# Unread products on TensorE in front of two layer norms of a two-block decoder kernel

## The chip, the cores and the metric

The kernel runs on one core of a Trainium2 chip. It is one program in which five engines work side by side and meet at semaphores: TensorE (PE; the load of its stationary operand is PEld), VectorE (DVE), ScalarE (ACT), GpSimd (POOL) and SyncE (SP, which issues the DMAs). The metric is the device time of one execution in microseconds (us), as a median of several runs.

## The reference

Four sequences of 512 tokens with 128 features (`x`) and four contexts of 77 tokens pass through two decoder blocks with residuals. Each part reads a layer norm of `x` over the 128 features.

```python
x = x + _L0_attn_ref(_layernorm(x), ...)         # test-time training: gated MLP, two Muon steps
x = x + _L0_xattn_ref(_layernorm(x), ctx, ...)   # 16 heads of 8, 77 keys
x = x + _L0_ffn_ref(_layernorm(x), w_up, w_down) # ternary weights, 128 -> 512 -> 128
x = x + _L1_attn_ref(_layernorm(x), ...)         # 16 heads, values of 64, 512 keys
x = x + _L1_xattn_ref(ctx, _layernorm(x), ...)   # 8 heads of 64, 589 keys
x = x + _L1_ffn_ref(_layernorm(x), ...)          # causal attention, then 8 experts, top 2

def _layernorm(x, axis=-1, eps=1e-05):
    m = jnp.mean(x, axis=axis, keepdims=True)
    v = jnp.var(x, axis=axis, keepdims=True)
    return (x - m) / jnp.sqrt(v + eps)

def _L0_ffn_ref(x, w_up, w_down):                # both products go through this
    def _ternary_linear(x, w):
        ...
        rms = jnp.sqrt(jnp.sum(x * x, axis=-1, keepdims=True)) / jnp.sqrt(jnp.asarray(d, x.dtype))
        x_norm = x / (rms + EPS)
        return jnp.einsum('bsd,fd->bsf', x_norm, w_q)
    h = jax.nn.gelu(_ternary_linear(x, w_up), approximate=False)
    return _ternary_linear(h, w_down)
```

## The kernel before, in words

All weights stand in SBUF. The first part (test-time training) is done for all four sequences together and ends at about 458 us of the span; from there a loop over the four sequences ("batches" 0 to 3) does the other five parts one after the other, each over four tiles of 128 tokens (`QT` = 4, `P` = 128). Each engine has its own list of instructions, written out by hand in the order in which it runs, and waits at semaphores for the others.

PSUM has eight banks of 512 float32 columns. `bank(k)` names one of them. The places in the list of TensorE around the change are these.

- The cross attention ends with its output projection (L1208) into bank 6. VectorE adds it to `X` (L1929).
- The feed-forward begins with the layer norm: VectorE takes statistics (L213, L216, L223), GpSimd raises the variance to the power -1/2 (L233), VectorE writes the normalised rows `YN` (L228) one tile at a time and raises `batch_ln_done` for each. TensorE waits for them in `turn_tiles` (L1109), which transposes them into bank 7; ScalarE copies that to `YT` (L1580). `turn_rows` is `turn_tiles` and then the wait for this copy.
- Then come the up-projections (L1215, four products into banks 0 to 3). ScalarE applies the gelu (L1598), scaled by a factor per row (`root`) that VectorE and GpSimd have worked out from `YN` meanwhile (L1935 to L1941, L914). TensorE transposes the results (L1221, banks 4 and 5), ScalarE copies them (L1601), and the down-projections (L1226) go to bank 6.
- VectorE adds these to `X` (L1954), and the layer norm of the self attention follows in the same way, with its transposes again at L1109. Then come the projections to keys (L1232) and queries (L1233). ScalarE adds the bias (L1605, L1607), VectorE applies the leaky step (L1960) and splits each result into a rounded part and a rest (L1912, L1914, the tile `PARTS`). TensorE picks heads out of these (L351, L353, with the selections `PICKK` and `PICKQ`), works out values in between (L1239, L1241) and begins the scores (L377).

Two kinds of product appear. With float32 operands one product of 512 columns is two instructions in the profile (`f32 x2`). Tiles declared float32r (`ident_r`, `max_T`, `PARTS`, the selections) are multiplied in one instruction; the profile prints their type as f32 also. `max_T` (128 x 512) holds row maxima of the cross attention, `ident_r` the identity.

The kernel has other layer norms of the same form, in front of the cross attention, the second cross attention, the causal attention and the experts.

Of the kernel before, what the change touches and what calls it, by code (L numbers as in the profile page):

```python
# [35 lines left out]
def decoder_kernel(nc, x, ctx_1024, qkv_w, qkv_b, qn_scale, qn_bias, kn_scale, kn_bias, ttt_gate, ttt_val,  # L36
# [4 lines left out]
    with stack:  # L41
        def sb(name, shape, dt=F32):
            return stack.enter_context(nc.sbuf_tensor(name, shape, dt))
# [22 lines left out]
        max_T = sb("max_T", [P, SEQ], F32R)  # L66
# [54 lines left out]
        ident_r = sb("ident_r", [P, P], F32R)  # L121
# [72 lines left out]
        def bank(i, n=512):  # L194
            return PSUM[:, i, 0:n]
# [732 lines left out]
        def _(pe):  # L928
            T = nc.tensor
# [48 lines left out]
            with pe.Fori(0, STEPS) as step:  # L978
# [10 lines left out]
                for t in range(TILES):  # L989
                    n, par = step * TILES + t, t % 2  # L990
# [62 lines left out]
                for i in range(3):  # L1053
                    pe.wait_ge(s_Ms, (step * 3 + 1) * 3 + i + 1)
                    T.matmul(bank((0, 1, 6)[i]), nM[i], nx[i], start=True, stop=True).then_inc(s_XN, 1)
                    for m in range(M):
                        last = T.matmul(PSUM[:, 3 + i, m * P:(m + 1) * P], nx[i][:, m * P:(m + 1) * P], nM[i],
                                        start=True, stop=True)
# [46 lines left out]
            def turn_tiles(src, norm=None):  # L1105
                for j in range(QT):
                    if norm is not None:
                        pe.wait_ge(n_b.done, QT * (norm - 1) + (j + 1))
                    last = T.transpose(PSUM[:, 7, j * P:(j + 1) * P], src[:, j, :], ident[:, :])  # L1109
                last.then_inc(s_bT, 1)  # L1110


            def project_context(n):
                pe.wait_ge(s_ctx, n + 1)
                pe.wait_ge(s_b_qs, n + 1)
                T.matmul(bank(7, CTX), W0T[:, 1, :], CT[:, :], start=True, stop=True).then_inc(s_b_k, 1)
                T.matmul(PSUM[0:CTX, 6, 0:P], CT[:, :], W0T[:, 2, :], start=True, stop=True).then_inc(s_b_v, 1)
# [26 lines left out]
            turn_first(0, 1)  # L1144
            project_queries(0)
            project_context(0)
            for t in range(QT):
                first_scores(0, t)
            for b in range(BATCH):
# [3 lines left out]
                def turn_rows(src):  # L1153

                    turn_tiles(src, b * NLN + next(lns))
                    pe.wait_ge(s_bTs, b * NTR + next(trs))
# [33 lines left out]
                for j in range(4):  # L1190
                    pe.wait_ge(s_x_exp, X0 + b * 4 + max(j + 1, 3))
                    for g in range(GROUPS):
                        last = T.matmul(PSUM[g * LANE:(g + 1) * LANE, 4 + j, :], VP[0:CTX, 0, 4 * g + j, :], PT0[j][:, g, :],
                                        start=True, stop=True)
# [12 lines left out]
                for t in range(QT):  # L1207
                    last = T.matmul(PSUM[:, 6, t * P:(t + 1) * P], Qraw[:, t * P:(t + 1) * P], W0T[:, 3, :],  # L1208
                                    start=True, stop=True)
                last.then_inc(s_b_o, 1)  # L1210


                turn_rows(YN)
                for t in range(QT):
                    T.matmul(bank(t), YT[:, t * P:(t + 1) * P], upT[:, :], start=True, stop=True).then_inc(s_c_u, 1)  # L1215
# [7 lines left out]
                for t in range(QT):  # L1223
                    pe.wait_ge(s_c_Ts, b * QT + t + 1)
                    for m in range(M):
                        last = T.matmul(PSUM[:, 6, t * P:(t + 1) * P], HTC[:, t, m * P:(m + 1) * P], downT[:, m, :],  # L1226
                                        start=(m == 0), stop=(m == M - 1))
                last.then_inc(s_c_o, 1)


                turn_rows(YN)
                T.matmul(bank(1), WcT[:, P:2 * P], YT[:, :], start=True, stop=True).then_inc(s_d_q, 1)  # L1232
                T.matmul(bank(0), WcT[:, 0:P], YT[:, :], start=True, stop=True).then_inc(s_d_q, 1)  # L1233
# [107 lines left out]
                for i in range(UNITS + 2):  # L1341
# [4 lines left out]
                    k = i - 2  # L1346
# [54 lines left out]
                for t in range(QT):  # L1401
                    last = T.matmul(PSUM[:, 6, t * E:(t + 1) * E], YT[:, t * P:(t + 1) * P], gateW[:, :],
                                    start=True, stop=True)
# [26 lines left out]
                for t in range(QT):  # L1430
                    last = T.matmul(PSUM[:, 6, t * P:(t + 1) * P], combT[:, t * P:(t + 1) * P], b2r[:, :],
                                    start=True, stop=True)
                last.then_inc(s_f_b2, 1)
                for e in range(1, E):
                    if e + 1 < E:
                        up(e + 1)
                    if b + 1 < BATCH:
                        if e == 3:
                            turn_first(b + 1, b * NLN + next(lns))
                        if e == 4:  # L1440
                            project_queries(b + 1)
                        if e == 5:
                            project_context(b + 1)
                        if e == 7:
                            pe.wait_ge(s_f_hs, (b + 1) * E * M)
                            first_scores(b + 1, 0)
                    down(e)
# [680 lines left out]
```

## Time and profile before

| what | value |
|---|---|
| median of 3 runs | 2180.7 us (2179.98 to 2181.07) |
| profiled execution | 2183.8 us, its span 2182.1 us |
| mean granted clock of TensorE over the span | 0.919 of full |
| TensorE busy | 1860.4 us (85%), 10313 instructions |
| VectorE, ScalarE, GpSimd busy | 1041.6 us (48%), 890.9 us (41%), 466.4 us (21%) |
| chain of work that ended last, by engine | PE 65%, issue 10%, DVE 8%, ACT 6%, POOL 5% |

The span is the time from the first to the last instruction of the profiled execution. The granted clock is the share of TensorE's clock pulses that the chip let through: 1.00 or 0.50 at any time, a number between them for a stretch that holds both. A busy engine is one that has an instruction under way; a TensorE at half clock is as busy as one at full clock, and gets half as much done.

### The profile page before, as it was taken

How to read it: one execution, taken by the hardware profiler on the slowest of the kernel's cores; microseconds unless marked ns; L12 is line 12 of the kernel's file. 1: busy time of each engine (PE TensorE's matmuls, PEld its weight loads, DVE VectorE, ACT ScalarE, POOL GpSimd, SP SyncE). 2: the span in 40 equal slices, each digit the busy share in tenths (PEclk: the TensorE clock that was granted, in tenths of full speed). 3: DMA queues.
4: the chain of work that ended last, by engine and by line, in shares of the span. 5: the costliest groups of instructions: out<-in, count | busy, mean ns of one | idle time of the engine just before them, and what ended most of it. 6: DMA issues, size and time to landing. Idle time of an engine off the chain costs nothing.

```text
span 2182.1 us, 26879 instructions
## 1 busy us (share of the span) xinstructions
PE 1860.4 (85%) x10313; PEld 1085.1 (50%) x10313; DVE 1041.6 (48%) x2106; ACT 890.9 (41%) x1422; POOL 466.4 (21%) x555
## 2 busy tenths in 40 slices
PE   4698898977998988879898897898988978989788
PEld 3344644634454555544555564445554743555556
DVE  5575475544643353456333534463335255533442
ACT  2222222223535453345353633452635425535443
POOL 2475275300330021003300300042003001500020
PEclk8799999978999999989999998799999988999999
DMA  7000000000000000000000000000000000000000
GB/s 195 1 1 0 0 0 0 1 0 1 0 2 0 1 1 1 6 0 1 1 1 1 1 1 5 0 1 1 1 1 1 1 6 0 1 1 1 1 1 6
DMA packets 18259, 13.26 MB, mean 6 GB/s; under 512 B 7643, under 2 KB 14783, under 8 KB 18143
## 3 DMA queue, kind: packets, MB, share of 16 engines
q1 hardware_dynamic: 17951, 11.65, 1.9%
q8 instruction: 78, 1.28, 0.2%
q14 instruction: 38, 0.31, 0.0%
q10 hardware_dynamic: 192, 0.02, 0.0%
HBM read 10.55 MB, written 1.05 MB: 5 GB/s over the span
## 4 chain that ended last, share of the span: by engine, by line
PE 65%; issue 10%; DVE 8%; ACT 6%; POOL 5%; POOLq 5%; DVEq 1%; DMA 0%; SPq 0%; ACTq 0%
PE PSUM L1252 6%; PE PSUM L1418 5%; PE PSUM L1410 5%; PE PSUM L1296 5%; PE PSUM L421 4%; PE PSUM L1320 3%; PE PSUM L377 3%; PE PSUM L434 3%; POOLq L860 2%; PE PSUM L1383 2%; PE PSUM L1306 2%; POOLq L858 2%; POOL OTA L862 2%; POOL OTA L857 2%; PE PSUM L399 2%
## 5 line engine op out<-in xcount | busy, mean ns | idle before, releaser
L568 DVE TENSOR_REDUCE negmax<-PSUM 128x2 f32<-128x1024 f32 (+3 forms) x256 | 257.6, 1020 | 111.4 <-PE PSUM L383 63.8
L550 ACT ACTIVATE PTA<-PSUM 128x1024 f32<-128x1024 f32 (+1 forms) x224 | 214.4, 964 | 127.6 <-PE PSUM L421 119.0
L233 POOL TENSOR_TENSOR rstd<-var,neg_half 128x4 f32<-128x4 f32 (+1 forms) x33 | 33.5, 1015 | 974.3 <-DVE var L223 920.8
L2004 DVE TENSOR_REDUCE nmax<-PSUM 128x1 f32<-128x589 f32 x128 | 98.7, 771 | 177.0 <-PE PSUM L1297 177.0
L1252 PE MATMUL PSUM<-PTA,VA 128*64 128x512 f32 x512 | 145.7, 647 | 4.8 <-ACT OTA L529 2.2
L1665 ACT ACTIVATE PTA<-PSUM,V 128x512 f32<-128x512 f32 x128 | 88.1, 689 | 132.3 <-PE PSUM L1410 129.4
L1296 PE MATMUL PSUM<-KMA,QXA 128*128 128x512 f32 x256 | 136.4, 615 | 5.7 <-ACT VA L1624 3.1
L421 PE MATMUL PSUM<-QSTACK,KSTACK 64*128 64x512 f32 (+3 forms) x512 | 111.2, 454 | 21.9 <-DVE negmax L568 7.2
L1410 PE MATMUL PSUM<-YT,W 128*128 128x512 f32 x256 | 123.4, 630 | 0.0
L1418 PEld LDWEIGHTS PSUM<-W,PTA 128*128 128x128 f32 x1024 | 118.2, 192 | 10.0 <-issue 9.9
L1418 PE MATMUL PSUM<-W,PTA 128*128 128x128 f32 x1024 | 119.7, 275 | 0.0
L377 PE MATMUL PSUM<-KSTACK,QSTACK 64*128 64x512 f32 (+3 forms) x512 | 103.5, 407 | 11.0 <-ACT QSTACK L518 4.5
L1631 ACT ACTIVATE PB<-PSUM,nmax 128x589 f32<-128x589 f32 x88 | 66.4, 755 | 85.5 <-DVE nmax L2004 85.5
L2077 DVE SCALAR_TENSOR_TENSOR Y<-PSUM,comb,Y 128x128 f32<-128x128 f32 x128 | 36.0, 343 | 133.3 <-PE PSUM L1418 133.0
L421 PEld LDWEIGHTS PSUM<-QSTACK,KSTACK 64*128 64x128 f32 x512 | 46.7, 190 | 100.6 <-ACT PTA L550 52.5
L1320 PE MATMUL PSUM<-PTA,VA 128*64 128x512 f32 (+1 forms) x320 | 77.5, 604 | 4.9 <-ACT PTA L1639 4.9
L524 ACT ACTIVATE QSTACK<-PSUM 32x512 fp32r<-32x512 f32 (+1 forms) x96 | 56.9, 592 | 59.3 <-PE PSUM L399 58.9
L1297 PEld LDWEIGHTS PSUM<-KMA,QXA 128*128 128x128 f32 x256 | 48.7, 190 | 61.5 <-issue 61.5
L1410 PEld LDWEIGHTS PSUM<-YT,W 128*128 128x128 f32 x256 | 49.8, 204 | 53.3 <-issue 52.6
L1639 ACT ACTIVATE PTA<-PSUM 128x512 f32<-128x512 f32 x128 | 75.5, 590 | 1.3 <-PE PSUM L1309 0.8
L1580 ACT ACTIVATE YT<-PSUM 128x512 f32<-128x512 f32 x16 | 9.6, 598 | 152.0 <-PE PSUM L1109 152.0
L634 POOL TENSOR_TENSOR QXA<-PTA 128x1024 f32<-128x1024 f32 x16 | 37.8, 2362 | 153.4 <-ACT PTA L550 153.4
(412 smaller groups left out, 3779.9 us busy)
## 6 DMA issues: line engine op xcount, KB each, us to landing
W<-in_L_ffn_W_dram SPq DMA_DIRECT2D x1, 2048.0 KB
out_dram<-X SPq DMA_DIRECT2D x4, 256.0 KB, 2.3
PTA<-in_L_attn_Wc_dram SPq DMA_DIRECT2D x1, 640.0 KB
PTA<-in_L_attn_Wo_dram SPq DMA_DIRECT2D x1, 512.0 KB
Wkv<-in_L_xattn_Wkv_dram SPq DMA_DIRECT2D x1, 512.0 KB
KMA<-in_L_attn_ttt_proj_dram SPq DMA_DIRECT2D x1, 256.0 KB
QXA<-in_L_ffn_w_up_dram SPq DMA_DIRECT2D x1, 256.0 KB
QXA<-in_L_ffn_w_down_dram SPq DMA_DIRECT2D x1, 256.0 KB
```

Of the source, the lines that this page charges most:

```text
L377: last = T.matmul(PSUM[:, k + e, at:at + w], QSTACK[rows, s, t * P:(t + 1) * P], KSTACK[rows, s, 0:w], start=True, stop=not a.causal)
L421: last = T.matmul(PSUM[:, a.scoresT_bank(k) + e, at:at + w], KSTACK[rows, s, c * P:(c + 1) * P], QSTACK[rows, s, a.first(c):SEQ], start=Tr ...
L550: A.activation(probs, PSUM[:, at:at + 2, 0:probs.shape[2]], ACT.Exp).then_inc(m_exp, 1)
L568: last = Vv.tensor_reduce(negmax[:, s % 2, t, :], PSUM[:, k:k + 2, at:at + a.width(t)], AX.X, ALU.max, negate=True)
L1252: last = T.matmul(PSUM[e * VD:(e + 1) * VD, 6, :], V1[:, c, h * VD:(h + 1) * VD], full.probsT(s, c)[:, e, :], start=(c == 0), stop=(c == Q ...
L1296: T.matmul(bank(sb_), QX[:, h // 2, t * P:(t + 1) * P], KM8[:, h, 0:SEQ], start=True, stop=True)
L1320: last = T.matmul(PSUM[e * XD:(e + 1) * XD, 6, :], VX[0:rows, c, h * XD:(h + 1) * XD], PTe[0:rows, h % 3, c, :], start=(c == 0), stop=(c = ...
L1410: T.matmul(bank(m), W1[:, e, m * P:(m + 1) * P], YT[:, :], start=True, stop=True).then_inc(s_f_h, 1)
L1418: last = T.matmul(PSUM[:, 4 + e % 2, t * P:(t + 1) * P], HE[:, e % 2, m, t * P:(t + 1) * P], W2[:, e, m, :], start=(m == 0), stop=(m == M ...
L1639: A.activation(PTe[:, h % 3, 0:4, t * P:(t + 1) * P], bank(4 + k % 2).rearrange("p (c q) -> p c q", c=4), ACT.Copy).then_inc(s_moved, 1)
L1665: A.activation(HE[:, e % 2, m, :], bank(m), ACT.Relu, bias=V[:, B1C + e * M + m:B1C + e * M + m + 1])\
L2004: Vv.tensor_reduce(nmax[:, 0, i % 3:i % 3 + 1], PSF[:, at:at + XK], AX.X, ALU.max, negate=True).then_inc(s_max, 1)
```

## The change

A helper issues `n` products of `ident_r` and `max_T` into bank `k`. Nothing reads what they write, and they raise no semaphore. It is called with 14 in front of the feed-forward's layer norm and with 13 in front of the self attention's, both into bank 5, once in each batch; the other layer norms have no such call.

```diff
@@ -1110,6 +1110,10 @@
                 last.then_inc(s_bT, 1)
 
 
+            def keep_streaming(k, n):
+                for _ in range(n):
+                    T.matmul(bank(k), ident_r[:, :], max_T[:, :], start=True, stop=True)
+
             def project_context(n):
                 pe.wait_ge(s_ctx, n + 1)
                 pe.wait_ge(s_b_qs, n + 1)
@@ -1210,6 +1214,7 @@
                 last.then_inc(s_b_o, 1)
 
 
+                keep_streaming(5, 14)
                 turn_rows(YN)
                 for t in range(QT):
                     T.matmul(bank(t), YT[:, t * P:(t + 1) * P], upT[:, :], start=True, stop=True).then_inc(s_c_u, 1)
@@ -1228,6 +1233,7 @@
                 last.then_inc(s_c_o, 1)
 
 
+                keep_streaming(5, 13)
                 turn_rows(YN)
                 T.matmul(bank(1), WcT[:, P:2 * P], YT[:, :], start=True, stop=True).then_inc(s_d_q, 1)
                 T.matmul(bank(0), WcT[:, 0:P], YT[:, :], start=True, stop=True).then_inc(s_d_q, 1)
```

On TensorE the place in front of the feed-forward reads as follows with the change, with the semaphore that each row waits for (lines behind the helper are four or more higher than before, so that L1212 is L1208 of before, and L1220 is L1215):

```order
L1212 MATMUL PSUM<-W0T,QXA 128x128 [waits dgu_ready__x0_turned_stored]
L1212 MATMUL PSUM<-W0T,QXA 128x128 x3
L1115 MATMUL PSUM<-max_T,ident_r 128x512 x14
L1109 MATMUL PSUM<-ident,YN 128x128 [waits batch_ln_done] x4
L1220 MATMUL PSUM<-upT,YT 128x512 [waits rows_T_ready]
```

The 14 products stand between the output projection and the transposes, without a wait of their own; the order of all other rows is as before, on this engine and on the others. In front of the self attention (L1231 is L1226 of before, L1238 and L1239 are L1232 and L1233) it reads:

```order
L1231 MATMUL PSUM<-downT,PTA 128x128 x3
L1115 MATMUL PSUM<-max_T,ident_r 128x512 x13
L1109 MATMUL PSUM<-ident,YN 128x128 [waits batch_ln_done] x4
L1238 MATMUL PSUM<-YT,WcT 128x512 [waits rows_T_ready]
L1239 MATMUL PSUM<-YT,WcT 128x512
```

The 13 products have come in between the last down-projection and the transposes.

## Rows read from the trace of the kernel before

**Rows 1.** The page, part 1: busy time of each engine, share, instructions.
```profile
PE 1860.4 (85%) x10313; PEld 1085.1 (50%) x10313; DVE 1041.6 (48%) x2106; ACT 890.9 (41%) x1422; POOL 466.4 (21%) x555
```

**Rows 2.** Timeline, batch 0, feed-forward: start, duration, instruction, [idle before, releaser].
```profile
498.68 1.16 PE L1208 MATMUL PSUM<-W0T,QXA 128*128 128x128 f32 x8 [0.69 <-ACT QXA L1591]
...
503.73 1.24 PE L1109 MATMUL PSUM<-ident,YN 128*128 128x128 f32 x4 [3.89 <-DVE YN L228]
...
505.65 5.48 PE L1215 MATMUL PSUM<-upT,YT 128*128 128x512 f32 x8 [0.69 <-ACT YT L1580]
...
506.89 0.18 DVE L1941 RECIPROCAL root<-root 128x4 f32<-128x4 f32 x1
...
507.81 1.28 ACT L1598 ACT_TABLE_LOAD   x1 [2.21 <-PE PSUM L1215]
...
511.17 0.69 ACT L1598 ACTIVATE VA<-PSUM,root 128x512 f32<-128x512 f32 x1 [0.17 <-PE PSUM L1215]
```

**Rows 3.** Timeline, batch 0, self attention, TensorE alone.
```profile
521.77 1.24 PE L1109 MATMUL PSUM<-ident,YN 128*128 128x128 f32 x4 [4.59 <-DVE YN L228]
...
523.70 2.07 PE L1232 MATMUL PSUM<-YT,WcT 128*128 128x512 f32 x2 [0.69 <-ACT YT L1580]
...
535.60 0.51 PE L377 MATMUL PSUM<-KSTACK,QSTACK 64*128 64x512 f32 x2
```

**Rows 4.** Timeline, batch 1, both places, TensorE alone.
```profile
930.06 6.60 PE L1215 MATMUL PSUM<-upT,YT 128*128 128x512 f32 x8 [0.69 <-ACT YT L1580]
...
948.97 2.07 PE L1232 MATMUL PSUM<-YT,WcT 128*128 128x512 f32 x2 [0.69 <-ACT YT L1580]
...
954.40 0.40 PE L351 MATMUL PSUM<-PARTS,PICKK 128*128 128x512 f32 x1
954.63 0.40 PE L353 MATMUL PSUM<-PARTS,PICKK 128*128 128x512 f32 x1
...
956.74 1.02 PE L1239 MATMUL PSUM<-WcT,YT 128*128 128x512 f32 x2
...
959.61 0.50 PE L377 MATMUL PSUM<-KSTACK,QSTACK 64*128 64x512 f32 x2
```

**Rows 5.** Stretches, batch 0: length, busy time by engine, granted clock (PEclk), DMA.
```profile
core 0: us, PE busy (x) PEld busy (x) DVE busy (x) ACT busy (x) POOL busy (x), PEclk, DMA share, GB/s
499.84:502.44 2.60, 0.00 (x0) 0.00 (x0) 2.11 (x10) 0.00 (x0) 0.16 (x1) 1.00 0.00 0
502.44:505.65 3.21, 1.24 (x4) 0.73 (x4) 2.05 (x12) 0.60 (x1) 0.90 (x2) 0.50 0.00 0
...
517.18:519.51 2.33, 0.00 (x1) 0.00 (x0) 2.14 (x10) 0.00 (x0) 0.00 (x0) 1.00 0.00 0
519.51:523.70 4.19, 1.25 (x5) 0.73 (x5) 1.64 (x9) 0.60 (x1) 1.01 (x1) 0.50 0.01 2
523.70:533.16 9.46, 8.38 (x13) 4.16 (x14) 3.53 (x6) 3.09 (x4) 0.00 (x0) 0.50 0.00 0
533.16:553.64 20.48, 19.57 (x60) 9.16 (x58) 12.21 (x16) 11.65 (x15) 0.00 (x0) 1.00 0.00 1
```

**Rows 6.** Stretches, batch 1, self attention, columns as in rows 5.
```profile
942.71:946.17 3.46, 0.00 (x0) 0.00 (x0) 2.54 (x13) 0.00 (x0) 0.58 (x1) 1.00 0.01 2
...
948.97:952.99 4.02, 3.77 (x4) 1.16 (x4) 1.12 (x2) 0.90 (x2) 0.00 (x0) 0.50 0.00 0
```

**Rows 7.** Stretches elsewhere with an idle TensorE or transposes alone, columns as in rows 5.
```profile
251.33:253.47 2.14, 0.00 (x1) 0.00 (x0) 1.38 (x2) 1.09 (x2) 0.70 (x1) 1.00 0.00 0
253.47:256.74 3.27, 3.27 (x16) 2.12 (x16) 0.22 (x1) 1.45 (x3) 3.12 (x3) 1.00 0.00 0
256.74:258.72 1.98, 0.01 (x2) 0.00 (x1) 1.90 (x4) 0.24 (x1) 1.84 (x3) 1.00 0.00 0
...
260.10:263.50 3.40, 3.40 (x8) 1.70 (x7) 1.54 (x3) 0.60 (x1) 3.12 (x3) 0.50 0.00 0
918.54:923.08 4.54, 3.11 (x24) 2.23 (x20) 2.62 (x9) 0.60 (x1) 0.00 (x0) 1.00 0.02 4
```

## The prediction, made before the changed kernel was run

> **What bounds the kernel now.** I read the page first [rows 1]: TensorE has work in 85% of the span, and the next engine, VectorE, in 48%, so time is won by keeping TensorE supplied or by running it faster. Its granted clock is the second thing to see: it stands at one of two levels, in full (1.00, 2.4 GHz) or at half (0.50, 1.2 GHz), and the mean of 0.919 in the table above says that half is granted for about a sixth of the span.
>
> Then the timeline of batch 0 around the two places of the change [rows 2, 3]. The feed-forward's layer norm leaves TensorE idle for 3.89 us, from the end of the output projection (L1208, to 499.84) to the first transpose (L1109, 503.73); VectorE and GpSimd work in between. After 1.24 us of transposes and 0.69 us of waiting for ScalarE's copy come the up-projections (L1215). The self attention's layer norm leaves 4.59 us (to 521.77), again 1.24 us of transposes, a short wait, and the q and k projections (L1232, L1233).
>
> The table of stretches says what the clock does there [rows 5]. It is granted in full for the first 2.60 us of the idle stretch of the feed-forward (499.84 to 502.44), and is at 0.50 from then on, so that the up-projections begin at half speed. In front of the self attention the same: 1.00 until 519.51, then 0.50 through the projections and the key and query picks, up to 533.16. In batch 1 the fall in front of the self attention comes 3.46 us into the idle stretch and the projections run at 0.50 again [rows 6]. All eight places (two in each of four batches) fall before the projections begin.
>
> **The change part by part.** It adds 4 x 27 = 108 products of 128x512 on TensorE, and nothing on any other engine; no semaphore is waited for or raised by them. Bank 5 has been read for the last time before each group, so nothing waits for its space.
>
> *Their own price.* The trace has the same kind of product, one pass over 512 columns with 128 rows, in the key picks: L351 at 954.40 and L353 at 954.63 start 0.23 us apart at full clock [rows 4]. So 14 take 3.2 us and 13 take 3.0 us. They lie in idle stretches of 3.89 and 4.59 us, in which the vector norm is on the path: they end about 0.7 and 1.6 us before the transposes become ready, and cost nothing. What hides them is the norm itself; if the clock were already at half when they begin they would not fit (a rival, below).
>
> *What a kept clock is worth in the feed-forward.* In batch 0 ScalarE's table load starts at 507.81, when the first product of L1215 is out, and the four gelus end at 511.17 + 0.69 = 511.86 [rows 2]. At full clock a pair of passes takes 1.02 us as in L1239 [rows 4], against 2.07 in L1232 [rows 3], so the first product would be out 1.05 us earlier, at 506.8. But the gelu also needs the row scale, which VectorE finishes at 506.89 + 0.18 = 507.07. The scale is then late next: the table load comes 0.7 us earlier instead of 1.05. The wait of 0.17 us in front of the last gelu goes too. Gain 0.9 us. In batch 1 all of L1215 runs at half clock and takes 6.60 instead of 5.48 us [rows 2, 4], and the last gelu waits for it: gain 0.9 + 1.1 = 2.0 us. Batches 2 and 3 repeat them in the same view (5.27 and 6.60 us). If all four keep the clock: 2 x (0.9 + 2.0) = 5.8 us.
>
> *What it is worth in the self attention.* From the start of L1232 to the first scores (L377) batch 0 takes 535.60 - 523.70 = 11.90 us, all of it at half clock up to 533.16, and batch 1 takes 959.61 - 948.97 = 10.64 us, in which only L1232 and L1233 run at half clock [rows 3, 4, 6]. With these at full clock too the first pair is out 1.05 us earlier and VectorE's split of the keys starts earlier by as much: 9.59 us. Gains 2.3 and 1.05 us; batches 2 and 3 repeat them (11.74 and 10.63 us). If all four keep the clock: 6.7 us. Behind it TensorE works without a pause up to 552.74 [rows 5], so that the gain is passed on.
>
> *Does the clock stay?* This the trace does not show for a stretch filled in this way; I bound it from both sides by what TensorE does between the products' end and the projections. Below, nothing is kept: 0 us; above, all eight places: 12.5 us. In the feed-forward about 0.7 us of idle time is left, then four transposes spread over 1.24 us, then 0.69 us idle. In the self attention it is 1.6 us, the transposes and 0.69 us. The nearest rows [rows 7]: a stretch of 4.54 us with nothing but the transposes of L1200 and L1204, in which TensorE is idle for 1.43 us in pieces, is granted 1.00 to its end. An idle stretch of 2.14 us between dense products kept the clock; one of 1.98 us, 3.3 us later, was followed by a fall at 260.1. The feed-forward, with two rests of 0.7 us and transposes between them, is nearest to the row of transposes, which held; the self attention, with 1.6 + 0.69 us of rest, is nearest to the two idle stretches, of which one held and one, the shorter, did not. I take three of four places kept in the feed-forward (4.35 us) and one of four in the self attention (1.7 us).
>
> The trace thus shows that transposes alone held the full clock for 4.54 us. The Trainium skill says the opposite in "TensorE: Matmul & The Clock Gate", section "Part 4: PE-mode transpose": transposes do not count as activity for the clock. By that the feed-forward's quiet stretch would be 0.7 + 1.24 + 0.69 = 2.6 us, longer than the one that held, and the sum near zero instead of 6 us; the row speaks against it, though its transposes are denser than these.
>
> **Sum.** 4.35 + 1.7 = 6.0 us. The profiled execution took 2183.8 us (a span of 2182.1 and 1.7 around it), 3.1 us above the median of the runs, 2180.7. Off the profiled one that is 2177.8; off the median 2174.7, which I forecast.
>
> **The rivals.**
> *Both hold everywhere.* Then all of 12.5 us comes: 2168.2. For it: the products leave at most 1.6 us idle in one piece. Against it: 1.6 and 0.69 us with only four transposes between them resemble the idle stretch of 1.98 us after which it fell.
> *The clock falls all the same (no change).* The fall is then put off by about the 3 us of the products. In batch 0 it came 2.60 us into the idle stretch, and would come at 502.9 + 2.6 = 505.5, just before L1215. What remains are places where the fall lands a little into the projections, 0 to 0.4 us each, so 0 to 3 us in all: 2179 as a middle. The rule on transposes (previous part) would have this outcome. For it: all eight places fall now. Against: the row of transposes at full clock.
> *The products meet half the clock (slower).* At half clock a pass takes twice as long (2.07 against 1.02), so 14 products take 6.4 us and hold the transposes back by 6.4 - 3.9 = 2.5 us, and 13 take 6.0 and hold back 1.4 us. All eight places: 4 x (2.5 + 1.4) = 15.6 us, 2196.3; it decides from two feed-forward places on (5.0 us, 2185.7). Against it: the clock stood at 1.00 when the idle stretch began in all that I read [rows 5, 6]. For it: a fall that comes late may last into the down-projection L1226 and so to the next group of products.
>
> **How the numbers follow.** Forecast 0.53, both hold 0.15, falls all the same 0.24, slower 0.08. A measurement of this kernel can tell 0.2% (4.4 us) from no change. The forecast's own spread is about 3 us either way, since it stands for three or four places kept of eight; 4.4 us need three of them, so I count 0.45 of its 0.53 as faster and the rest as no change. Faster: 0.45 + 0.15 = 0.60. No change: 0.24 + 0.08 = 0.32. Slower: 0.08. The range reaches from all places kept (2168) to just above no gain (2181.5): it leaves out the slower case and some of the ends.
>
> **What would show it.** In the profile of the changed kernel: 14 and 13 products 0.23 us apart that end before the layer norm's last step, idle stretches in front of L1109 of about 0.7 and 1.6 us, transposes that start no later after the norm than before, and a granted clock of 1.00 at the start of the up-projections in most batches, with L1215 at about 3.6 us. In the self attention I expect 0.50 at L1232 in most batches. The forecast is wrong if L1215 begins at 0.50 everywhere (too high a gain), if the q and k projections also begin at 1.00 everywhere (too low), or if the products are some 0.46 us apart and the transposes wait for them.

## The result, and the profile after

The changed kernel takes 2195.22 us (median of 8 runs, 2192.41 to 2196.26) against 2181.41 us of the kernel before (2179.98 to 2182.78): a ratio of 1.0061 with a 95% interval of 1.005 to 1.0072. It is 13.8 us slower, where 6 us of gain were forecast, and above the top of the forecast's range, 2181.5. Timed again with the later kernels it takes 2204.69 us (2191.64 to 2216.88); there the ratio is 1.0116 (1.0082 to 1.0151).

The page of the changed kernel answers to [rows 1]:

```profile
span 2191.0 us, 27095 instructions
...
PE 1892.3 (86%) x10421; PEld 1105.6 (50%) x10421; DVE 1041.2 (48%) x2106; ACT 891.1 (41%) x1422; POOL 466.5 (21%) x555
```

108 products more, and 31.9 us more of busy TensorE, of which the products themselves explain 25 (108 x 0.23). The mean granted clock is 0.921, a little above the 0.919 of before. So the clock was kept better on the whole, and the kernel is slower all the same.

At the two places the products cost what they were priced at. The timeline of batch 0 answers to [rows 2, 3]; columns are start, duration, instruction, and the idle time before it:

```profile
497.82 1.16 PE L1212 MATMUL PSUM<-W0T,QXA 128*128 128x128 f32 x8 [0.69 <-ACT QXA L1597]
...
498.74 3.44 PE L1115 MATMUL PSUM<-max_T,ident_r 128*128 128x512 f32 x14
...
502.88 1.10 PE L1109 MATMUL PSUM<-ident,YN 128*128 128x128 f32 x4 [0.70 <-DVE YN L228]
...
504.66 3.70 PE L1220 MATMUL PSUM<-upT,YT 128*128 128x512 f32 x8 [0.69 <-ACT YT L1586]
...
505.87 1.28 ACT L1604 ACT_TABLE_LOAD   x1 [1.26 <-PE PSUM L1220]
506.04 0.18 DVE L1947 RECIPROCAL root<-root 128x4 f32<-128x4 f32 x1
...
514.67 3.21 PE L1115 MATMUL PSUM<-max_T,ident_r 128*128 128x512 f32 x13
...
519.50 1.10 PE L1109 MATMUL PSUM<-ident,YN 128*128 128x128 f32 x4 [1.62 <-DVE YN L228]
...
521.28 1.78 PE L1238 MATMUL PSUM<-YT,WcT 128*128 128x512 f32 x2 [0.69 <-ACT YT L1586]
```

The 14 products take 3.44 us, rests of 0.70 and 1.62 us are left in front of the transposes, and the up-projections (L1220) take 3.70 us where L1215 took 5.48. The stretches of the same batch answer to [rows 5]; the seventh number is the granted clock:

```profile
498.98:502.88 3.90, 3.20 (x16) 2.29 (x14) 2.52 (x12) 0.00 (x0) 1.01 (x1) 1.00 0.00 0
502.88:504.66 1.78, 1.09 (x4) 0.55 (x5) 1.63 (x11) 0.60 (x1) 0.00 (x0) 1.00 0.00 0
504.66:508.20 3.54, 3.54 (x9) 1.57 (x10) 0.68 (x5) 2.32 (x3) 1.01 (x1) 1.00 0.00 0
...
518.00:521.28 3.28, 1.10 (x4) 0.56 (x4) 1.11 (x4) 0.60 (x1) 1.01 (x1) 1.00 0.01 2
...
521.61:525.02 3.41, 3.16 (x4) 0.67 (x2) 1.12 (x2) 0.90 (x2) 0.00 (x0) 0.50 0.00 0
```

In this batch the clock is held through the norm and the up-projections. In front of the self attention it falls after all, but 0.3 us into the projections (521.6) and not 4 us ahead of them.

The loss is far behind. The two profiled executions, whose spans differ by 8.9 us, show most of it. I cut each batch at the first instruction of six lines of before (L1208, L1232, L399, L1264, and from L397 to L1402 for the causal attention) and added up the four batches; "rest" is the span less the four columns:

| kernel, profiled execution | feed-forward | projections | paired self attention | causal attention | rest | span |
|---|---|---|---|---|---|---|
| before | 101.7 | 119.0 | 341.6 | 207.9 | 1411.9 | 2182.1 |
| changed | 95.8 | 120.7 | 346.2 | 215.6 | 1412.7 | 2191.0 |
| 14 alone (below) | 97.6 | 122.9 | 353.9 | 223.6 | 1414.0 | 2212.0 |
| 14 alone, later start | 93.9 | 125.1 | 341.5 | 204.3 | 1407.4 | 2172.2 |
| 16 and 18, later start | 93.1 | 118.7 | 336.2 | 206.3 | 1410.4 | 2164.7 |

In the changed kernel the feed-forwards gain 5.9 us and the projections lose 1.7; the paired attention loses 4.6 and the causal attention 7.7, and neither holds any instruction that was changed. These are the four paired attentions of the changed kernel, as stretches:

```profile
550.14:635.39 85.25, 81.14 (x500) 40.49 (x501) 48.16 (x61) 47.65 (x57) 35.56 (x16) 0.94 0.00 1
972.41:1061.00 88.59, 84.41 (x501) 41.77 (x501) 48.15 (x61) 47.67 (x57) 37.27 (x16) 0.90 0.00 1
1405.88:1494.48 88.60, 84.42 (x501) 41.73 (x501) 48.15 (x61) 47.66 (x57) 37.25 (x16) 0.90 0.00 1
1838.62:1922.38 83.76, 79.47 (x501) 39.92 (x501) 48.17 (x61) 47.65 (x57) 35.59 (x16) 0.96 0.00 1
```

The same instructions take 83.8, 85.3 or 88.6 us, and the clock goes with it: 0.96, 0.94, 0.90. In the kernel before all four take 85.3 to 85.6 us at 0.94. Where the clock goes in batch 1 the timeline of TensorE shows:

```profile
1045.39 1.95 PE L434 MATMUL PSUM<-ones_col,PB 128*128 128x1 f32 x16
1047.27 0.80 PE L421 MATMUL PSUM<-QSTACK,KSTACK 64*128 64x512 f32 x2
1047.99 1.97 PE L1258 MATMUL PSUM<-PTA,VA 128*64 128x512 f32 x4
...
1050.75 1.08 PE L1258 MATMUL PSUM<-PTA,VA 128*64 128x512 f32 x4
...
1055.56 1.95 PE L434 MATMUL PSUM<-ones_col,QXA 128*128 128x1 f32 x16
1057.43 1.94 PE L1258 MATMUL PSUM<-PTA,VA 128*64 128x512 f32 x4
1059.16 1.91 PE L444 MATMUL PSUM<-ident,rinv 128*64 128x128 f32 x16
```

Behind L434, sixteen instructions of a single column each (eight float32 products), the value products (L1258) take 1.97 and 1.94 us instead of 1.08: twice the clock has fallen there, though these rows show no wait in front of the fall. In the kernel before, the same rows in the same batch:

```profile
1050.69 1.95 PE L434 MATMUL PSUM<-ones_col,PB 128*128 128x1 f32 x16
...
1053.01 1.08 PE L1252 MATMUL PSUM<-PTA,VA 128*64 128x512 f32 x4
...
1059.64 1.95 PE L434 MATMUL PSUM<-ones_col,QXA 128*128 128x1 f32 x16
1061.51 1.08 PE L1252 MATMUL PSUM<-PTA,VA 128*64 128x512 f32 x4
1062.42 1.04 PE L444 MATMUL PSUM<-ident,rinv 128*64 128x128 f32 x16
```

Nothing falls: the granted clock is 1.00 from 1040.78 to 1063.39. The same work at another instant keeps the clock in one run and loses it in the other.

### The profile page after: what moved, and what is told of

Same layout as the page of the kernel before. It is cut to its first block, busy times and chain, and to the rows that moved or that the text cites. A ratio compares the mean times of both kernels' runs of the same rounds, so it can differ in the third digit from the quotient of the medians.

```text
span 2191.0 us, 27095 instructions
## 1 busy us (share of the span) xinstructions
PE 1892.3 (86%) x10421; PEld 1105.6 (50%) x10421; DVE 1041.2 (48%) x2106; ACT 891.1 (41%) x1422; POOL 466.5 (21%) x555
## 4 chain that ended last, share of the span: by engine, by line
PE 65%; issue 10%; DVE 8%; ACT 6%; POOL 5%; POOLq 5%; DVEq 1%; DMA 0%; SPq 0%; ACTq 0%
PE PSUM L1258 6%; PE PSUM L1424 5%; PE PSUM L1416 5%; PE PSUM L1302 5%; PE PSUM L421 4%; PE PSUM L1326 3%; PE PSUM L377 3%; PE PSUM L434 3%; POOLq L860 2%; PE PSUM L1389 2%; PE PSUM L1312 2%; POOLq L858 2%; POOL OTA L862 2%; POOL OTA L857 2%; PE PSUM L399 2%
## 5 line engine op out<-in xcount | busy, mean ns | idle before, releaser
L1258 PE MATMUL PSUM<-PTA,VA 128*64 128x512 f32 x512 | 148.7, 659 | 4.5 <-ACT OTA L529 1.8
L1637 ACT ACTIVATE PB<-PSUM,nmax 128x589 f32<-128x589 f32 x88 | 66.4, 755 | 85.5 <-DVE nmax L2010 85.5
```

The costliest lines, as they stand in the source:

```text
L1258: last = T.matmul(PSUM[e * VD:(e + 1) * VD, 6, :], V1[:, c, h * VD:(h + 1) * VD], full.probsT(s, c)[:, e, :], start=(c == 0), stop=(c == Q ...
```

## The experiments

Theory A says that a stage's time depends on where it begins against the chip's own changes of the clock, and that the change lost by moving the attentions to worse places. Theory B adds that these instants are not tied to the program's start, so that executions of one kernel may differ. Theory C, the rival, says that the products cost by their load, wherever they stand.

**before_again and after_again**: both kernels unchanged, for a second trace.

> The kernel before once more, for a second trace. Theory A (the falls of the clock are placed by where the program stands when it pauses, and stay put from run to run): the same stretches at half clock as in the first trace, within 1 us, span 2179 to 2184. Theory B (the falls move freely from one execution to the next): stretches at half clock shifted by up to 3 us, single ones come or go, but the span still within 2179 to 2184, since nearly all of them follow long pauses that hold a fall however it is placed.

> The changed kernel once more, for a second trace. In the first one the feed-forwards gained 5.9 us, and 12 us were lost in the paired self attention (batches 1 and 2, 3.3 and 3.1 us) and the causal attention (batches 1 and 2, 3.0 and 4.8 us), where half clock was granted for 17 and 16 us instead of 10 and 7 or 2. Theory A: the same batches lose again, by the same amounts within 0.5 us, span 2190 to 2195. Theory B: other batches lose, and the sum varies by several us from run to run.

The kernel before repeats itself: a span of 2180.6 us, and each stage within 0.06 us of the first trace. The changed kernel does not: its span is 2202.9 us (2204.65 us of device time). Now the paired attention takes 83.77, 88.52, 88.63 and 88.54 us, and the causal one 52.63, 55.97, 55.83 and 55.88 us, so that batch 3, which was quick in the first trace, is slow, and batch 0 has changed its form. This is theory B for the changed kernel, against A's "same batches"; what stays is that each stage takes one of a few times.

**ff_only and sa_only**: one call each.

```diff
-                keep_streaming(5, 13)        # ff_only
...
-                keep_streaming(5, 14)        # sa_only
```

> Only the 14 products in front of the feed-forward's norm. Theory A (alignment: what is lost lies far behind the products, in the two attentions, and depends on how far the program was shifted): the feed-forward gains about 5 us as in the changed kernel, the attentions lose another amount, between 0 and 12 us; total 2175 to 2190, not half of the changed kernel's loss. Theory C (each group of products costs by its own load, whatever the shift): about half the loss, 2188.

> Only the 13 products in front of the self attention's norm. Theory A: the projections gain at most 2 us, the attentions behind lose between 0 and 12 us depending on the shift: 2178 to 2192. Theory C (load): about half the loss of the changed kernel, 2188, and the sum of the two single parts' losses is the whole loss of 13.8 us.

ff_only takes 2215.65 us (2213.8 to 2216.44), 1.015 of before (1.0131 to 1.017): half of the change costs more than twice as much as all of it. The feed-forwards gain 4.1 us, and the attentions lose 12.4 and 15.7; both are slow in every batch, as this stretch of the paired one and the causal one behind it show:

```profile
983.27:1071.72 88.45, 84.27 (x500) 41.69 (x501) 48.17 (x61) 47.55 (x57) 37.06 (x16) 0.91 0.00 1
...
1216.98:1272.98 56.00, 45.78 (x420) 26.79 (x418) 30.16 (x65) 29.43 (x39) 18.73 (x67) 0.85 0.01 1
```

It is more than theory A's range allowed (up to 2190), but against C's sum of parts. sa_only takes 2182.40 and 2182.42 us in two executions and 2216.78 to 2217.13 us in four: one program, two times 34 us apart, and nothing between. The same load in every execution can't do that. Nor does the upper time need the products: the kernel before took 2216.9 to 2217.7 us in three of its 51 later executions. No trace shows an upper one; that of sa_only (of a 2182.40 us execution) has the attentions of the kernel before, within 0.1 us.

**ff_only_late3, both_late3 and before_late11**: the paired attention starts later, by unread statistics on VectorE.

```diff
                     dve.wait_ge(s_d_vx, b * 8 + n + 1)
+                    for i in range(3 * (n == 7)):
+                        Vv.bn_stats(st[:, i, :], YN[:, i, :])
```

(With eleven of them a drain stands behind each four, and they use four slots in turn.)

> The kernel with the 14 feed-forward products alone (2215.65 us) and, in each batch, three extra statistics instructions on VectorE (0.65 us in all, results unread) in front of the last value tile of the self attention, so that the paired attention starts 0.65 us later. Theory A (alignment): the traces so far show two times for the same paired attention, 85.2 to 85.6 and 88.4 to 88.6 us, and for the causal attention 51.1 to 53.0 and 55.8 to 56.0, set by where the stage begins against the changes of the clock; 0.65 us more moves both to the quicker one, so that added idle work makes the kernel some 30 us faster: 2180 to 2190. Theory C (the products cost by their load): 4 x 0.65 = 2.6 us slower, 2218.

> The changed kernel with the same 0.65 us of extra VectorE work in each batch. Theory A: the paired and the causal attention come back to 85.5 and 51 to 53 us in most batches, and with the gain of the feed-forward kept the total is 2178 to 2188, below the changed kernel (2192 to 2205). Theory C: 2.6 us above the changed kernel.

> The kernel before, without any products, with eleven such statistics instructions in each batch, about 2.8 us. Theory A: this start is one at which the paired and the causal attention are slow, so that 11 us of extra work cost far more than 11: in batch 0 the paired attention takes 88.5 + 2.8, the causal one 55.9; total 2205 to 2230. Theory C, or no effect of the place: 4 x 2.8 = 11 us, 2193.

ff_only_late3 takes 2176.05 us (2173.91 to 2185.7; ratio to before 0.9986, 0.9973 to 0.9999); four of its twelve executions took 2185 to 2186 us. The median lies a little below theory A's 2180 to 2190. Each batch does 0.64 us more, the start of L399 in batch 0 moves from 549.79 to 550.43, and the kernel is 39.6 us quicker than without it. The same two stages as above:

```profile
974.00:1059.31 85.31, 81.01 (x501) 40.52 (x501) 48.17 (x61) 47.58 (x57) 35.59 (x16) 0.94 0.00 1
...
1203.60:1254.66 51.06, 40.48 (x419) 23.57 (x417) 30.27 (x65) 29.20 (x39) 18.78 (x67) 0.98 0.00 1
```

All four paired attentions take 85.3 to 85.5 us and all four causal ones 51.1. The products stand where they stood, so C has no way to this result. both_late3 takes 2177.73 us (2174.95 to 2203.19; 1.0007, 0.9982 to 1.0031), below the changed kernel by 17 to 27 us. before_late11, with no product in it, takes 2207.51 us (2199.31 to 2208.36; 1.0118, 1.0103 to 1.0133): 25 us for some 10 us of extra work (eleven instructions, 2.57 us in each batch). I had named batch 0's paired attention as the slow one; in its trace (a 2199.31 us execution) it is batch 2's, with 88.55, and the causal one behind it with 55.89; the other three paired ones take 83.7 to 84.4. So the places can be made bad without products, but which batch meets one I could not tell ahead.

**ff_only_late1**: one such instruction, 0.22 us, in place of three.

> The 14 feed-forward products alone, and one extra statistics instruction (0.22 us) in each batch where three of them (0.65 us) took the time from 2215.65 to 2176. Theory A with the place as cause: the paired attention begins 0.22 us later, which the traces so far still show as slow in three batches of four; 2205 to 2218, so that the first third of the extra work brings little and the rest everything. If the effect of the extra work were gradual: 2202.

2207.09 us (2190.48 to 2208.69; 1.0094, 1.0063 to 1.0125). The paired attention stays at 88.5 us in all four batches, and the causal one at 55.8 to 56.0 in three. Batch 0's paired attention:

```profile
550.48:639.03 88.55, 84.38 (x501) 41.67 (x501) 48.18 (x61) 47.59 (x57) 37.19 (x16) 0.90 0.00 1
```

The effect comes in a step between 0.22 and 0.65 us, as a place would have it.

The traces also say what makes a place good or bad. Within each of the 14 traces all recorded changes of the clock lie on one grid of equal steps, to within 0.01 us. Against the start of the program the grid lies differently from one execution to the next: the first fall comes 24.57 us behind the first instruction in one trace of the kernel before and 23.11 us in the other. Thirteen of the traces have the paired attention's own instructions unchanged, which makes 52 of these stages. All 16 that begin within 0.45 us of a step of the grid, on either side, take 88.4 to 88.7 us; all 36 that begin 0.49 us or more from the nearest step take 83.7 to 85.6 us. In batch 0 it begins 0.09 us ahead of a step in ff_only (88.44 us), 0.08 us behind one in ff_only_late1 (88.55 us), and 0.66 us behind one in ff_only_late3 (85.49 us). Of the causal attentions, 15 of the 16 behind a slow paired one take 55.8 to 56.0 us; the other 37 take 51.0 to 53.0.

**ff_only_sums**: dense unread products in front of the column sums.

```diff
+                for _ in range(0 if a.causal else 2):
+                    T.matmul(PSUM[:, 7, 8:SEQ], ident_r[:, :], max_T[:, 8:SEQ], start=True, stop=True)
                 for t in range(QT):
                     for e in range(2):
```

> The 14 feed-forward products alone (paired attention 88.4 to 88.6 us, at half clock for 16.7 to 17.1 us of it), and two unread one-pass products of 504 columns in front of each of the eight groups of column sums (L434, sixteen products of one column, 1.95 us) of the paired attention, 0.46 us each. In the traces the falls inside the paired attention come just behind such a group. Theory A1 (these thin groups are where the clock is lost when the place is bad): the falls in the stage's second half go, half clock for 7 to 11 us per batch in place of 17; the stage itself takes 85.5 + 3.7 = 89 us, since the products cost what they save. Theory A2 (something else in the stage drops the clock): half clock stays at 16 to 17 us and the stage takes 92.

2208.8 us (2207.82 to 2209.5; 1.0125, 1.011 to 1.014); the paired attention takes 90.1 us, between A1's 89 and A2's 92, and has 13.7 us at half clock in each batch, between A1's 7 to 11 and A2's 16 to 17. One fall of two is left in its second half in batch 0:

```profile
615.00:619.97 4.97, 4.97 (x36) 3.20 (x34) 2.09 (x4) 1.32 (x2) 1.90 (x1) 1.00 0.00 0
619.99:623.38 3.39, 3.33 (x10) 0.62 (x7) 2.66 (x4) 2.28 (x3) 0.49 (x1) 0.50 0.00 0
623.40:642.00 18.60, 18.31 (x132) 10.30 (x128) 3.98 (x6) 8.55 (x11) 9.25 (x5) 1.00 0.00 1
```

It comes 0.8 us behind a group of sums that had its two dense products in front. So the experiment does not decide between A1 and A2: what in the stage lets the clock go stays open.

**fill_16_18 and fill_late5**: more products, and then five statistics instructions too.

```diff
-                keep_streaming(5, 14)
+                keep_streaming(5, 16)
...
-                keep_streaming(5, 13)
+                keep_streaming(5, 18)
```

> 16 and 18 products instead of 14 and 13, so that rests of about 0.2 us are left in front of the transposes at both places. If the self attention's projections lost the clock because of the rest of 1.6 us behind 13 products, they now run at full clock in most batches: feed-forward stage about 23.2 us, projection stage about 28 instead of 28.9 to 30.7. Theory A says nothing on the sign of the total, since the attentions behind start elsewhere: 2165 to 2205. Theory C: more products, more loss, above 2195.

> 16 and 18 products, which gave 2170 to 2176 in six executions and 2194 to 2197 in six, and five extra statistics instructions on VectorE (about 1.2 us) in front of the paired attention in each batch, so that it should begin at a quick place whichever way the projections went. Theory A: one group of times, 2168 to 2182, median below that of before. Theory C: 5 us above the kernel with 16 and 18 products, 2190.

fill_16_18 takes 2170.2 to 2176.51 us in six executions and 2194.2 to 2196.94 in six (ratio 1.0007, 0.9968 to 1.0045). In its trace (of a 2171.19 us execution) the feed-forwards run at full clock in all four batches (23.2 to 23.6 us), but the projections only in one: 28.3 us there, 28.9 to 29.1 in the others. The rest behind the products was therefore not the whole reason. after_timed is the changed kernel beside the last group of kernels:

> The changed kernel unchanged, timed on one chip beside the next three. Theory A: the time takes one of a few values that depend on which batches start the paired attention at a bad place; 2192 to 2205 as seen, single executions up to 2216; one batch more in the slow form of both attentions is worth 6 to 10 us.

It spreads from 2191.64 to 2216.88 us. fill_late5 takes 2165.4 us (2164.89 to 2166.72 in all five executions), a ratio of 0.9927 (0.9914 to 0.994): 0.7% below the kernel before, the quickest of all, and below theory A's 2168 to 2182. Its stretches of the projections, batches 0 to 3:

```profile
521.25:551.05 29.80, 25.48 (x73) 11.83 (x73) 17.27 (x27) 14.72 (x18) 0.00 (x0) 0.94 0.00 0
944.38:974.51 30.13, 25.66 (x72) 12.53 (x72) 17.27 (x27) 14.72 (x18) 0.00 (x0) 0.94 0.00 0
1365.12:1394.48 29.36, 24.20 (x72) 11.55 (x72) 17.27 (x27) 14.72 (x18) 0.00 (x0) 1.00 0.00 0
1784.98:1814.33 29.35, 24.18 (x73) 11.55 (x73) 17.27 (x27) 14.72 (x18) 0.00 (x0) 1.00 0.00 1
```

Two of four now keep the clock throughout, with some 1.2 us of idle work in each, and the paired attention takes 84.0 to 84.2 us.

## Why the prediction was wrong

*The price of the products* was right: 0.23 us each, hidden by the norm, the transposes never late. So the forecast's slower rival, that the products meet half the clock, has the right sign by chance and the wrong mechanism; it did not happen in any trace, in none of which two neighbouring products of a group start more than 0.32 us apart.

*The feed-forward* had the right mechanism, and its sum is near by two errors that partly cancel: 5.9 us for 4.35. Two batches, not three, held the clock through the up-projections; in the other two it fell 0.6 and 0.8 us into L1220. But a kept place was worth more than forecast: the batches gained 1.6, 2.7, 0.1 and 1.5 us. The step "the scale is then late next" failed: ScalarE's table load begins at 505.87 and the scale is only done at 506.04 + 0.18 = 506.22, so the load does not wait for it. It begins 1.21 us behind the start of the up-projections instead of 2.16 us, 0.95 us earlier where I took 0.7.

*The projections* lost 1.7 us where 1.7 of gain were forecast. In batch 0 the 3 us by which the fall came later put it inside L1238, so that L1239 still ran at half; the clock was back for the picks, and this batch gained 1.6 us. In the other three the clock fell as late, within 0.3 us of the start of L1238, came back, and fell a second time at the query picks. Batch 1 shows it:

```profile
941.45:944.87 3.42, 3.15 (x4) 1.18 (x4) 0.32 (x1) 0.90 (x2) 0.00 (x0) 0.50 0.00 0
944.88:948.27 3.39, 1.57 (x5) 0.67 (x4) 3.06 (x6) 1.14 (x2) 0.00 (x0) 1.00 0.00 0
948.28:951.69 3.41, 3.22 (x6) 1.82 (x6) 0.13 (x1) 1.69 (x2) 0.00 (x0) 0.50 0.00 0
```

The kernel before has no second fall there. These three batches lost 1.5, 0.5 and 1.3 us, and the forecast has no term for it.

*The step that failed* is the sentence "Behind it TensorE works without a pause up to 552.74, so that the gain is passed on". A stretch without a pause is not one without falls: the paired attention has rows that keep TensorE busy and still lose the clock, and the causal attention spends some 17 us at half clock in place of 2 when it begins at a bad place (55.9 us at 0.85 against 51.1 at 0.98). In both of its traces the kernel before begins these stages at good places; six of its 51 later executions took 2191 to 2218 us, and no trace shows those. The 108 products moved the stages, and in the profiled execution lost 12.3 us there against 4.2 gained in front. ff_only_late3 shows the cause: the stage begins 0.64 us later, and 39.6 us come back. All my rivals treated a fall as something that happens at the two places; none asked what a shift of 1 to 3 us does to the falls behind.

The Trainium skill offers a reason why one program can take two times, in "TensorE: Matmul & The Clock Gate", section "What's actually happening" of its first part: the window over which the chip watches TensorE's activity runs freely and does not start with the kernel. The two traces of the kernel before, with their first falls at 24.57 and 23.11 us, agree with that; no run here shows the monitor itself.

My reading of the transposes needs a correction. I took 2.14 us as the longest idle stretch that held the clock, but an idle TensorE stood at 1.00 for 2.60 us and for 3.46 us before the clock fell [rows 5, 6]. So the changed kernel's batch 0, in which only four transposes stood between 502.2 and 504.66 at 1.00, does not decide whether transposes hold the clock. The row of 4.54 us with transposes alone [rows 7] speaks for it, and the same stretch in batches 2 and 3 of that trace, of 4.81 and 4.55 us, is at 1.00 too. The Trainium skill's statement in "TensorE: Matmul & The Clock Gate", section "Part 4: PE-mode transpose", which I weighed before, is not borne out by these three stretches.

*What stays open*: which rows of the paired and the causal attention let the clock go (ff_only_sums does not decide it), why a start near a step of the grid leads to more falls, and how to tell ahead of a run where a stage will begin against the grid.

## What to carry to other kernels

Where TensorE's clock rises and falls many times, as here, a small shift of the program can cost or give more than the edit itself, so an edit there is judged by the stages behind it and by many executions, and a gain at its own place proves nothing about the whole. Before filling an idle stretch, look in the trace for later stages that hold the clock only just, and try the edit with a few added fractions of a microsecond; here 0.64 us in each batch took away a loss of 1.5% (ratio 0.9986), and the best form is 0.7% below the kernel before.

## What the hardware showed that I had not expected

The mean clock was no guide to the time: 0.921 at a span of 2191.0 us, 0.919 at 2182.1. What counts is which work the half clock meets. In the trace of the kernel before TensorE had no instruction under way in some 103 of the 355 us at half clock; in that of the changed kernel it was 80 of 345, so that less half clock met more work. The clock also falls while TensorE is busy, as behind 1.95 us of single-column products (L434) in the changed kernel's batch 1. And added idle work made a kernel 39.6 us quicker.
